# The last sequence's attention tail moved into the layers' prologue, and the query relayout moved to ScalarE's DMA queue

### What does this kernel compute?

```python
x = x + self_attn(layernorm(x))                  # 16 heads of 8, causal
x = x + self_attn(layernorm(x)) + cross_attn(layernorm(x), ctx)   # as y @ Wp + bp
h = layernorm(x)                                 # goes into the layers; x is kept for the end
for layer in range(6):                           # 16 heads of 64, window 32
    hs = shift_tokens(h)                         # half of the channels one token later
    q, k, v = split(hs @ Wqkv)
    q, k = rotary(l2norm(q) * qs), rotary(l2norm(k) * ks)
    h = h + local_attention(q, k, v) @ Wo
    hs = shift_tokens(h)
    a, gate = split(layernorm(hs) @ W1 + b1)
    h = h + (a * gelu(gate)) @ W2 + b2
out = x + h
```

### Which lines change?

In the attention part, the last sequence's second block ended with a series of steps: transpose the outputs, divide them by their denominators, transpose again, project, add to the residual, normalise, transpose and shift. These steps leave the attention block and stand in the layers' block, between the first item's projections and rotations. The tiles that they need live in `y_t`, which the layers first write later. The first sequence's tokens are shifted in the attention block.

The prologue and item 0 are no longer loops but an explicit list of calls for each engine, in which item 1's projections begin among item 0's scores; the loop starts at item 1. The two query DMAs of each group of four heads are issued from ScalarE's queue in place of SyncE's, in all twelve items. The load of layer 1's weights is issued at the start of the layers' block in place of behind item 0's pairs. The warm-up at the very start has twenty matmuls of 128 columns in place of ten of 256.

The diff, cut to its core (declarations, buffer moves and the rest of the lists left out):

```diff
 LN_EPS = 1e-5
 MASKED = -1e30
 VEC = 16
-WARM = 10
+WARM = 20
 
 
 def spans(*widths):
...
             copy_outputs(3)
-            take_normed(3)
-            take_roots(5)
-            take_tokens(5)
 
         @block.vector
         def _(dve):
...
             copy_out(UNITS - 1)
             copy_outputs(3)
-            divide_outputs(3)
-            add_outputs(3)
-            moments_of_outputs(3)
-            norm(5, x_out)
+            dve.wait_ge(h_set, 5)
+            shift_tokens(nc, t_layer.xs[:, 0, FRONT:FRONT + T], t_layer.x[:, 0, :]).then_inc(t_layer.shifted_in, 1)
 
         @block.tensor
         def _(pe):
...
 
             mix(UNITS - 2)
-            free_probs(UNITS)
-            turn_outputs(3)
-            turn_normed(3)
-            project_out(3)
-            turn_tokens(5)
...
-            def pair_heads(n, j):
-
-                src_k, src_q = laid_k[:, j % 2], laid_q[:, j % 2]
+            def pair_keys(n, j):
+
...
-                sp.wait_ge(laid, PROJ * n + 2 * j + 2)
-                for ab in range(2):
-                    sp.dma_start(q_pairs[ab:P:2, j], src_q[:, ab]).then_inc(paired[j], 16)
...
+            load_weights(1)
             for n in range(ITEMS):
                 for j in range(QUADS):
-                    pair_heads(n, j)
-                if prepares(n):
+                    pair_keys(n, j)
+                if n and prepares(n):
                     load_weights(layer_of(n) + 1)
...
-            for m in range(PROJ):
-                add_halves(0, m)
-                rotate(0, m)
-            for it in range(ITEMS):
+            add_halves(0, 0)
+            add_halves(0, 1)
+            rotate(0, 0)
+            rotate(0, 1)
...
 
+            def pair_queries(n, j):
+
+                src_q = laid_q[:, j % 2]
+                if n:
+                    act.wait_ge(scored, QUADS * (n - 1) + j + 1)
+                act.wait_ge(laid, PROJ * n + 2 * j + 2)
+                for ab in range(2):
+                    nc.scalar.dma_start(q_pairs[ab:P:2, j], src_q[:, ab]).then_inc(paired[j], 16)
+
...
 
+            def take_last_normed():
+
+                act.wait_ge(last_on_sum, 1)
+                nc.scalar.activation(on_t[:, LAST * T:], p_score[:, 0, 0:T], ACT.Identity, bias=bias_v[:, 1:2])\
+                    .then_inc(last_on_set, 1)
...
+                nc.scalar.copy(x[:, LAST, :], p_score[:, 0, 0:T]).then_inc(last_x_set, 1)
+
             def gelu(it, m):
                 act.wait_ge(h_sum, 3 * it + m + 1)
...
                                      bias=b1[:, layer_of(it) % 2, 3 + m:4 + m]).then_inc(gated, 1)
 
             round_inputs(0)
+            square(0, 0)
+            square(0, 1)
+            take_last_normed()
             copy_windows(0, 0)
-            for m in range(PROJ):
-                square(0, m)
-                if m in (1, 2):
-                    copy_windows(0, m)
-                if m >= 2 and m % 2 == 0:
-                    invert_norms(0, m // 2 - 1)
-            invert_norms(0, QUADS - 1)
-            for it in range(ITEMS + 1):
...
+            pair_queries(0, 0)
+            square(0, 5)
+            invert_norms(0, 1)
+            take_last_roots()
+            square(0, 6)
+            square(0, 7)
+            invert_norms(0, 2)
+            pair_queries(0, 1)
+            invert_norms(0, 3)
+            take_last_tokens()
+            pair_queries(0, 2)
+            round_inputs(1)
+            pair_queries(0, 3)
+            exponentials(0, 0)
+            square(1, 0)
+            exponentials(0, 1)
+            round_next_weights(1)
+            square(1, 1)
+            copy_turned(0, 0)
...
+                    pair_queries(n, 0)
                     square(n, 6)
                     copy_windows(n, 2)
                     square(n, 7)
                     invert_norms(n, 2)
+                    pair_queries(n, 1)
                     invert_norms(n, 3)
                 if prepares(it):
                     round_next_weights(layer_of(it) + 1)
+                if makes:
+                    pair_queries(n, 2)
+                    pair_queries(n, 3)
 
         @block.vector
         def _(dve):
 
-            nc.vector.memset(xs[:, :, 0:FRONT], 0.0)
-            nc.vector.memset(xs[:, :, FRONT + T:], 0.0)
-            nc.vector.memset(xs[64:P, :, FRONT:FRONT + 1], 0.0).then_inc(pads_set, 1)
             nc.vector.memset(xs2[64:P, 0:1], 0.0).then_inc(pads_set, 1)
             nc.vector.memset(eps[:], LN_EPS).then_inc(pads_set, 1)
             dve.wait_ge(pads_set, 4)
...
+                nc.vector.reciprocal(last_rden, o[:, :, 8:25:16]).then_inc(last_inv, 1)
+                dve.wait_ge(last_inv, 1)
+                for i in range(2):
+                    last = nc.vector.tensor_tensor(out=to[i], in0=o[:, :, 16 * i:16 * i + 8],
...
+                                        in1=x_mid[:, last_tiles].rearrange("p t n -> p (t n)"), op=ALU.add)\
+                    .then_inc(last_y_set, 1)
+
+            def find_last_moments():
...
+
             split_inputs(0)
-            for j in range(QUADS):
-                scale(0, 2 * j)
-                scale(0, 2 * j + 1)
-                if j:
-                    lay(0, 2 * j - 2)
-                    lay(0, 2 * j - 1)
-            lay(0, PROJ - 2)
-            lay(0, PROJ - 1)
-            for it in range(ITEMS + 1):
+            divide_last()
+            scale(0, 0)
+            scale(0, 1)
+            scale(0, 2)
+            lay(0, 0)
+            scale(0, 3)
+            lay(0, 1)
+            scale(0, 4)
+            add_last()
+            find_last_moments()
+            scale(0, 5)
+            lay(0, 2)
+            lay(0, 3)
+            scale(0, 6)
+            scale(0, 7)
+            norm_last()
+            lay(0, 4)
+            lay(0, 5)
+            shift_last()
+            lay(0, 6)
+            lay(0, 7)
+            highest(0, 0)
+            split_inputs(1)
+            highest(0, 1)
+            denominators(0, 0)
+            scale(1, 0)
...
+            def turn_last_outputs():
+
+
+                for t in range(2):
+                    for g in range(4):
+                        last = nc.tensor.transpose(p_turn[:, t, g * P:(g + 1) * P], o_t[:, g, t * P:(t + 1) * P], ident[:])
+                last.then_inc(last_turned, 1)
...
+            def project_last():
+                nc.tensor.matmul(p_score[:, 1, 0:T].rearrange("p (t n) -> p t n", n=P), ones,
+                                 w_last[:, 1].unsqueeze(1).broadcast_to([P, 2, P]), start=True, stop=True)
+                pe.wait_ge(last_on_set, 1)
+                for t in range(2):
+                    at = LAST * T + t * P
+                    last = nc.tensor.matmul(p_score[:, 1, t * P:(t + 1) * P], on_t[:, at:at + P], w_last[:, 0], start=False,
+                                            stop=True, skip_group_check=True)
+                last.then_inc(last_y_sum, 1)
...
+            turn_last_outputs()
+            project(0, 0)
+            project(0, 1)
+            turn_last_normed()
             turn_windows(0, 0)
-            for m in range(PROJ):
-                project(0, m)
-                if m in (1, 2):
-                    turn_windows(0, m)
-                if m:
-                    sum_squares(0, m - 1)
-
-            sum_squares(0, PROJ - 1)
-            for it in range(ITEMS + 1):
+            sum_squares(0, 0)
+            project(0, 2)
+            sum_squares(0, 1)
+            project(0, 3)
+            project_last()
+            turn_windows(0, 1)
+            project(0, 4)
+            sum_squares(0, 2)
+            turn_windows(0, 2)
+            project(0, 5)
+            sum_squares(0, 3)
+            project(0, 6)
+            sum_squares(0, 4)
+            project(0, 7)
+            sum_squares(0, 5)
+            sum_squares(0, 6)
+            sum_squares(0, 7)
+            turn_last_tokens()
+            pe.wait_ge(last_x_set, 1)
+            scores(0, 0)
+            scores(0, 1)
+            shift(0, 0)
+            project(1, 0)
+            shift(0, 1)
+            scores(0, 2)
+            project(1, 1)
+            scores(0, 3)
+            turn_probs(0, 0)
+            shift(0, 2)
+            sum_squares(1, 0)
+            shift(0, 3)
+            turn_probs(0, 1)
+            project(1, 2)
+            sum_squares(1, 1)
+            project(1, 3)
+            turn_probs(0, 2)
+            turn_probs(0, 3)
+            pe.wait_ge(turned_out, 3)
+            turn_windows(1, 0)
+            sum_squares(1, 2)
+            pe.wait_ge(exped, QUADS)
+            pe.wait_ge(turned_out, QUADS)
+            mix(0, 0)
+            project(1, 4)
+            project(1, 5)
+            mix(0, 1)
+            sum_squares(1, 3)
+            project(1, 6)
+            pe.wait_ge(turned_out, 4)
...
-        transformer_layers(nc, d["w_layers"], tiles)
+        transformer_layers(nc, d["w_layers"], stream, tiles)
```

(245 more changed lines are left out.)

49 lines of the change are left out of this document (21 added, 28 removed).

### What does the profiler show before the change?

One profiled execution on the slowest core, in us unless ns is written; L12 is line 12 of the kernel. 1 busy time (PEld: TensorE's weight loads), 2 busy tenths in 40 slices (PEclk: granted clock), 3 DMA queues, 4 the chain that ended last, 5 costly groups with the idle time before them and its releaser, 6 DMA issues. The chain is left out here.

```text
span 658.5 us, 13963 instructions; the slowest of 8 cores (647.0 to 658.5 us)
## 1 busy us (share of the span) xinstructions
PE 596.8 (91%) x5162; PEld 461.1 (70%) x5162; DVE 443.1 (67%) x904; ACT 373.5 (57%) x730; POOL 328.2 (50%) x314
## 2 busy tenths in 40 slices
PE   7999998947789998999999999899998999989885
PEld 5766675736468786787867788587876878778663
DVE  4577746537538696776868778696885869768512
ACT  3576757524336663756647575565746667464512
POOL 2450000007428874578836778277763887447200
PEclk8799999978779999999999999999999999999968
DMA  8200000001432214231161302613035220302100
GB/s 209 76 1 2 2 1 1 2 0 33 135 126 68 62 34 134 128 98 33 48 230 36 110 1 78 218 37 93 3 97 196 65 67 24 106 1 77 53 0 17
DMA packets 32771, 44.48 MB, mean 68 GB/s; under 512 B 5312, under 2 KB 31680, under 8 KB 31936
## 3 DMA queue, kind: packets, MB, share of 16 engines
q1 hardware_dynamic: 32704, 43.59, 22.0%
HBM read 18.14 MB, written 0.26 MB: 28 GB/s over the span
## 5 line engine op out<-in xcount | busy, mean ns | idle before, releaser
L1149 POOL TENSOR_TENSOR f_sqs<-f_sq 128x256 f32<-128x256 f32 x96 | 78.3, 818 | 162.9 <-ACT f_sq L1229 161.4
L1159 POOL TENSOR_TENSOR f_rot<-f_up,f_vp 128x512 f32<-128x512 f32 x96 | 129.7, 1360 | 20.6 <-DVE f_laid_k L1394 19.1
L1648 PE MATMUL f_plast<-f_y_t,t_w_vo 128*128 128x256 f32 x384 | 92.8, 387 | 0.6 <-ACT f_y_t L1277 0.6
L1166 POOL TENSOR_TENSOR f_prob<-f_prob,f_rden 128x512 f32<-128x512 f32 x48 | 52.6, 1097 | 78.3 <-DVE f_rden L1416 78.1
L1383 DVE TENSOR_TENSOR f_up<-f_pqk,t_straight 128x512 f32<-128x512 f32 x96 | 65.7, 685 | 37.6 <-ACT f_sq L1229 25.0
L1648 PEld LDWEIGHTS f_plast<-f_y_t,t_w_vo 128*128 128x128 f32 x384 | 74.6, 195 | 12.0 <-ACT f_y_t L1277 1.4
L1229 ACT ACTIVATE f_sq<-f_pqk 128x512 f32<-128x512 f32 x96 | 57.2, 596 | 42.2 <-PE f_pqk L1537 41.0
L1535 PE MATMUL f_pqk<-f_xs_hi,t_wqk_hi 128*128 128x256 f32 x192 | 65.6, 342 | 0.0
L1384 DVE TENSOR_TENSOR f_vp<-f_pqk,t_crossed 128x512 f32<-128x512 f32 x96 | 65.1, 678 | 0.0
L1549 PE MATMUL f_plast<-f_sqs,t_head_ones 128*128 128x256 f32 x192 | 58.8, 398 | 4.8 <-POOL f_sqs L1149 4.8
L1630 PE MATMUL f_pscore<-f_prob_t,t_xw 64*128 64x256 f32 x384 | 57.1, 417 | 3.4 <-DVE f_y_t L1423 2.7
(11 more groups left out here) (177 smaller groups left out, 1246.1 us busy)
## 6 DMA issues: line engine op xcount, KB each, us to landing
t_raw<-w_layers SPq DMA_DIRECT2D x6, 2632.0 KB, 9.9
t_k_pairs<-f_laid_k SPq DMA_DIRECT2D x192, 64.0 KB, 2.0
t_q_pairs<-f_laid_q SPq DMA_DIRECT2D x96, 128.0 KB, 2.1
a_w<-w_attn SPq DMA_DIRECT2D x1, 576.0 KB, 6.1
t_trig<-consts SPq DMA_DIRECT2D x1, 512.0 KB, 6.2
a_x<-x SPq DMA_DIRECT2D x2, 128.0 KB, 3.7
out<-stream SPq DMA_DIRECT2D x1, 256.0 KB, 2.3
a_w<-w_attn SPq DMA_DIRECT2D x1, 196.0 KB, 4.1
```

What stands on the lines that cost most here:

```text
L1149: nc.gpsimd.tensor_tensor(out=sqs[:, m % 2], in0=sq[:, m % 2, 0], in1=sq[:, m % 2, 1], op=ALU.add)\
L1159: nc.gpsimd.tensor_tensor(out=rot[:, k % 3], in0=up[:, m % 2], in1=vp[:, m % 2, ::-1, :], op=ALU.add).then_inc(rotated, 1)
L1648: last = nc.tensor.matmul(p_att, w_vo[:, layer_of(it) % 2, head, :], y_t[:, head, :], start=(head == 0), stop=(head == HEADS - 1))
```

### What were the times without the change?

| what | value |
|---|---|
| device time, median of 3 runs | 662.47 us (660.67 to 708.51) |
| the profiled execution, its own time | 660.34 us |
| its span, slowest core | 658.5 us |
| spans of the 8 cores | 647.0 to 658.5 us |
| TensorE (PE) matmul busy | 596.8 us, 91% |
| VectorE (DVE) busy | 443.1 us, 67% |
| ScalarE (ACT) busy | 373.5 us, 57% |
| GpSimd (POOL) busy | 328.2 us, 50% |

### What happened to the run time?

The edit saved 3.3% of the run time.

The changed kernel took 638.39 us (median of 4, 636.04 to 640.25) beside 662.18 us before. The ratio is 0.9667, 95% interval 0.9631 to 0.9703, so about 22 us or 3.3% faster; the medians lie 23.8 us apart, which is within that interval. The few times near 700 to 710 us, of before and of one experiment, are executions in which the cores of one die ran at a lower clock; the ratios leave them out. The slowest core's span fell from 658.5 to 634.3 us.

What follows compares the result with a forecast made beforehand. The prediction saw no single engine setting the pace, but a waiting chain between two parts. Net gains of 8, 7 and 2 us sum to 17 us, taking 662.5 to 645 us, with 636 to 657 us 8 times in 10.

Steps and rivals of the forecast that it cites:

- the third term: Query pairs in all items: less TensorE waiting, minus DMA issue time on ScalarE's path; net 2 us.
- The tail leaves the path: Seam after the last attention unit: first item's projections start 9.5 us earlier, 1.5 us given back; net 8 us.
- The give-back: Prologue: the moved tail work joins VectorE, busy 15.00 of 21.30 us there, and gives back about 1.5 us.
- Item 1's projections fill item 0: After item 0's scores begin: second item's projections fill 6.7 us of TensorE idle; with a better clock, 7 us.
- The clock: Item 0's stretch after its scores begin: denser work should bring TensorE's clock from 0.72 nearer 0.98; within the 7 us.
- The query DMAs on ScalarE's queue: All items: 5 us of TensorE's 8.9 us waits for query pairs goes, 3 us of ScalarE issuing lands on the path.
- The way to the slower side: ScalarE: half of 52 us of issues ahead of TensorE's needs costs 26 against 20 us gained; 668 us; slower 0.05.

### Why was the prediction right, and where it was mis-sized?

The forecast was 645 us, 17 us faster, with a range of 636 to 657 us. Measured were 638.39 us, ratio 0.9667 (0.9631 to 0.9703), 22 us faster. The main cause of the gain is the one it named first: work of the second item (item 1) and of the last sequence's end now fills a seam in which TensorE stood or ran at a low clock. From the last attention matmul to the first item's feed-forward, the mean over the cores fell from 79.4 to 61.4 us (13.0 + 20.3 + 46.1 against 3.2 + 20.2 + 38.0). That is 18.0 of the 22.6 us by which the profiled executions differ on the mean over their cores; some 2 of the 18 belong to the query DMAs. The forecast's 8 + 7 + 2 us, for the tail, for item 1's projections and for the query DMAs, were in fact about 10, 6 and 6: the third term was sized at a third of what it gave.

*The tail leaves the path (9.5 us forecast, less 1.5 given back in the prologue, so 8).* The stretch between the last attention matmul and the first projection fell from 13.0 to 3.2 us, so 9.8. The give-back was sized nearly right, 1.2 us: the prologue took 19.0 us with the tail put ahead of it again and 20.2 with the tail inside. The explicit order won as much, 1.3 us against the 20.3 of before, which the forecast had not counted. With the tail put ahead again the kernel took 647.35 us, 9 us more.

*Item 1's projections fill item 0 (7 us forecast).* The stretch from the first item's scores to its feed-forward fell by 8.1 us, 46.1 to 38.0, but the order of the calls gave 5.5 to 5.9 of it and the next point the rest. With the queries on SyncE's queue and the new order kept the stretch took 40.2 us, 5.9 less than before. With item 0 back in the loop the kernel took 644.76 to 647.88 us and the stretch 45.5 us on the mean; on the three cores without the wait that the last point below describes it took 43.5, 5.5 more than with the new order. The clock came as said: 0.85 over this stretch on the slowest core before, 0.95 after, with TensorE busy 36.90 of 38.10 us.

*The query DMAs on ScalarE's queue (5 us gained, 3 us paid, net 2).* This is the step that was mis-sized. It charged ScalarE with 587 ns for each issue, some 52 us, mostly in its idle time, and put 3 us of that on the path. No such payment shows on the path. ScalarE's timeline in the changed kernel, start and duration:

```profile
266.99 0.63 ACT L1300 ACTIVATE f_rn<-f_rn 128x512 f32<-128x512 f32 x1
267.13 0.55 ACTq L1280 DMA_DIRECT2D t_q_pairs<-f_laid_q  x1
267.52 1.88 ACT L199 CAST t_wqk_hi<-t_raw 128x2048 fp32r<-128x2048 f32 x1
267.71 2.57 ACTq L1280 DMA_DIRECT2D t_q_pairs<-f_laid_q  x3
271.50 0.60 ACT L1322 ACTIVATE f_prob<-f_pscore 128x512 f32<-128x512 f32 x1 [2.09 <-PE f_pscore L1835]
```

The issues (ACTq) run beside the CAST and 0.9 us beyond its end, and the exponential after them waited 2.09 us for TensorE, not for them. In two places of each core ScalarE did stand for its issues, once in the prologue for 2.3 to 2.6 us and once in item 0 for 2.1:

```profile
143.26 0.37 ACT L1313 COPY t_xw<-f_pturn 128x256 f32<-128x256 f32 x1
144.59 1.27 ACTq L1280 DMA_DIRECT2D t_q_pairs<-f_laid_q  x2
145.96 0.60 ACT L1288 ACTIVATE f_sq<-f_pqk 128x512 f32<-128x512 f32 x1 [2.32 <-issue]
```

The square comes behind the issues in ScalarE's order, and they wait for VectorE's `lay`, so it waits for both. The path did not pay for it: the prologue took 20.2 us with the issues on ScalarE's queue and 20.3 on SyncE's, and item 0's stretch 38.0 beside 40.2. In the other items no idle time of ScalarE is put down to the issues.

Undone alone in the changed kernel this part cost 7.6 us (645.95 us); done alone on the kernel before it gained 4 to 5 (655.65 us beside 660.55, ratio 0.9941, interval 0.9909 to 0.9973). Both figures have its own new cost in them, the last point below, at an estimated 2 us on the mean over the cores (four of eight cores 4.1 us longer, and seven of eight 2.5 us longer, than those without it); why they differ by 3 us is open. On SyncE's queue the six issues of a group of four heads stood one behind the other; before, on the slowest core:

```profile
255.50 3.37 SPq L1108 DMA_DIRECT2D t_k_pairs<-f_laid_k  x4
258.92 1.21 SPq L1112 DMA_DIRECT2D t_q_pairs<-f_laid_q  x2
```

3.37 + 1.21 us of issuing, before a landing of 2.1 us. The Trainium skill, "DMA: Bandwidth & Descriptors", "Issuing engines are not separate DMA queues", says that starting DMAs from several engines saves only the time that the sequencer takes to start them, usually small beside the DMA. The trace agrees that this is what is saved, for landings stayed at 2.1 and 2.2 us; here it is not small, as six issues take longer than one landing.

*The way to the slower side (668 us, if half of the 52 us stood ahead of TensorE).* All that came of it were the two stands of ScalarE above, 4.4 to 4.7 us per core together, one of them ahead of a square, and they did not lengthen the path.

*What the change gave back, and nobody forecast.* The stretch from the first item's feed-forward to the end fell by only 3.9 us on the mean over the cores (434.9 to 431.0; with the queries on SyncE's queue it was 436.1). On four of eight cores one `lay` of the queries, VectorE's step that writes the buffer which the query DMAs read, took 2.84 us in place of 0.68. VectorE on such a core, in the changed kernel:

```profile
346.50 0.69 DVE L1521 SCALAR_TENSOR_TENSOR f_laid_k<-f_rn,f_rot 128x512 f32<-128x512 f32 x1 [2.58 <-DMA t_q_pairs<-f_laid_q]
347.11 2.85 DVE L1521 SCALAR_TENSOR_TENSOR f_laid_q<-f_rn,f_rot 128x512 f32<-128x512 f32 x1
349.88 0.41 DVE L1653 TENSOR_TENSOR f_xs<-f_plast,t_x 64x256 f32<-64x256 f32 x1
```

and GpSimd on the same core:

```profile
346.94 5.23 POOL L205 TENSOR_TENSOR t_wqk_lo<-t_raw,t_wqk_hi 128x1024 fp32r<-128x1024 f32 x2 [1.89 <-ACT t_wqk_hi L199]
```

`lay` had to wait until the query DMA of two groups before had read its buffer, 2.58 us, and so came 0.17 us behind the start of GpSimd's weight split. On a core where both started at 346.97 it took 0.68 us:

```profile
346.97 0.68 DVE L1521 SCALAR_TENSOR_TENSOR f_laid_q<-f_rn,f_rot 128x512 f32<-128x512 f32 x1
```

In the kernel before this `lay` began 1.17 us ahead of the split each time, on every core, and with the queries back on SyncE's queue 1.17 us or more. On the first core TensorE then waited 2.81 us for VectorE, and its clock fell to the lower level right behind. The wait, then windows of the first core, then the core without it:

```profile
350.88 1.19 PE L1979 MATMUL f_pqk<-f_xs,t_mean_w 128*128 128x256 f32 x2 [2.81 <-DVE f_xs L1654]
346.00:351.00 5.00, 2.19 (x63) 1.54 (x55) 4.45 (x5) 0.86 (x1) 4.06 (x2) 0.91 0.53 132
351.00:356.00 5.00, 5.00 (x30) 3.26 (x34) 2.79 (x6) 1.64 (x4) 2.21 (x2) 0.50 0.16 52
```

```profile
346.00:351.00 5.00, 4.54 (x83) 3.06 (x74) 4.57 (x9) 1.80 (x3) 4.03 (x2) 1.00 0.67 185
351.00:356.00 5.00, 4.81 (x79) 3.39 (x79) 2.81 (x7) 3.46 (x7) 4.09 (x4) 1.00 0.01 3
```

The granted clock of 0.50 is 1.2 GHz, and 30 matmuls went through in 5 us where the other core did 79. The two items around it took 41.4 and 41.8 us on the first core, and 39.0 and 39.1 on the other: 5 us, on the core that ended last. In the kernel before, and with the queries back on SyncE's queue, no `lay` of the queries took over 1.65 us on any core. With the new queue alone on the kernel before, seven of eight cores had one of 2.84 us, at the end of item 0's stretch, and with item 0 back in the loop five had one there; that is why those two kernels spent 46.4 and 45.5 us in this stretch, where the cores without it took 43.3 to 44.2. So the collision comes with the queue, through the later buffer.

In the changed kernel the stretch from the first item's feed-forward to the end took 433.1 us on the mean of the four cores with the long `lay` and 429.0 on the four without, and in a second profiled execution 433.4 and 428.2. The changed kernel with the warm-up of before, ten matmuls of 256 columns, took 635.24 us; none of its cores had a long `lay`, and this stretch took 429.0. That the collision is what the narrow warm-up lost is therefore likely. It is read from the traces, for no kernel took the collision away by itself, and why the warm-up's shape should decide it is open.

### What carries over to other kernels?

Where two parts of a kernel meet, ask what the second part needs from the first: here one sequence of two was enough, and everything behind it could be woven into the next prologue. Weave it by hand per engine only where a loop can't; the weaving gained some 16 us, and the tail itself cost the prologue 1.2. Before charging a DMA's issue to the engine whose queue it uses, look at what stands around it: it ran beside the instruction already under way, and held only the one behind it, which often would have waited anyway. After moving it, look at who waits for the buffers that it reads, since a few tenths of a microsecond there set who starts first.

### What did the runs show of the hardware?

Six issues on one queue, 0.55 to 0.59 us each but one of 1.54, together 4.6 us in the rows above, delay the last pair more than its landing of 2.1 us does. Two of the six on ScalarE's queue ran beside a CAST of 1.88 us that was already under way; where a square came behind them it began 0.1 us after the second issue, having stood 2.32 us.

A VectorE instruction of 0.68 us with two SBUF operands took 2.84 us when it started 0.17 us behind a GpSimd instruction over 1024 columns, and 0.68 us when both started together. Over all runs the 28 that began 0.06 to 0.58 us behind such a GpSimd instruction took 2.84 to 2.85 us each, and those that began up to 0.48 us ahead of one took 0.68 to 0.69. On the core of the rows above the GpSimd instruction ended 2.30 us after VectorE's had begun, and VectorE's 0.55 us later. The Trainium skill, "GPSIMD Engine Reference", in the table of its section "Specifications", names SBUF interfaces shared with VectorE, with contention for DVE instructions that have two SBUF inputs; the trace agrees, at a factor of four for this instruction.

After a single wait of TensorE of 2.81 us, amid stretches at 1.00, the clock stood at 0.50 over the next 5 us. It does not always follow: on another core of the same execution the same wait, 2.82 us, left the clock at 1.00 over the next 10 us.

```profile
351.50:356.50 5.00, 5.00 (x61) 3.41 (x61) 3.79 (x8) 2.94 (x6) 2.33 (x2) 1.00 0.16 52
356.50:361.50 5.00, 4.89 (x52) 3.71 (x51) 3.19 (x8) 3.39 (x7) 4.47 (x6) 1.00 0.01 3
```
